# Inverse softmax sums spread over the partitions by DMA through DRAM instead of by selection matmuls

## The diff under test

`inverse_hi`, `inverse_lo`, `spread_inverse` and the constants `sel` (1024 KB) and `low_rows` go. After the reciprocal four DMAs store it to a DRAM tensor, eight copies of each row; then a DMA for each pair loads 256 KB into one of four tiles `inv_wide`, each row onto 64 partitions, each copy read by eight of them. These DMAs are issued by SyncE, in its order with the loads of x, the expert weights and the stores of x1. `scale_out` reads `inv_wide` from SBUF, one pair a period in periods 4 to 11, and the projection waits only for its own pair and for the bank. After the last batch the first five expert chunks (`up`, `activate`, `weigh_hidden`) are placed ahead of the scaling and projection, and the last `y_norm` and `residual` behind the seventh.

```diff
+    EARLY = 5
...
-    sel = sb("sel", [P, PAIRS, 2, P], F32R)
...
-    low_rows = sb("low_rows", [P, 1])
     neg_max = sb("neg_max", [P, 2, TT, P])
     max_rows = sb("max_rows", [P, 2, S], F32R)
     inv_sum = sb("inv_sum", [P, S // 2])
-    inv_hi = sb("inv_hi", [P, S // 2], F32R)
-    inv_split = sb("inv_split", [P, S // 2], F32R)
+    INV_RING, COPIES = 4, 8
+    inv_wide = sb("inv_wide", [P, INV_RING, S])
...
-    INV_HI = 1
-    SPREAD = 2
+    INVERSE = 1
+    SCALE = 4
...
-        sp.dma_start(sel_raw[:], sel_d).then_inc(const_loaded, 16)
...
+        def store_inverse(a):
+
+            sp.wait_ge(inv_done, a + 1)
+            for k in range(4):
+                rows = inv_sum[32 * k:32 * k + PAIRS, :].unsqueeze(1).to_broadcast([PAIRS, COPIES, S // 2])
+                sp.dma_start(inverse_dram[a, :, k // 2, :, (k % 2) * (S // 2):(k % 2 + 1) * (S // 2)], rows).then_inc(inv_stored, 16)
+
+        def load_inverse(a, pair):
+            n = a * PAIRS + pair
+            if pair == 0:
+                sp.wait_ge(inv_stored, 4 * 16 * (a + 1))
+            if n >= INV_RING:
+                sp.wait_ge(scaled, n - INV_RING + 1)
+            source = inverse_dram[a, pair].rearrange("j c s -> (j c) s").unsqueeze(1).to_broadcast([2 * COPIES, HD // COPIES, S])
+            sp.dma_start(inv_wide[:, n % INV_RING, :], source).then_inc(inv_loaded[pair], 16)
+
+        def inverses(a):
+            store_inverse(a)
+            for pair in range(PAIRS):
+                load_inverse(a, pair)
...
@@ -511,6 +518,9 @@
             if not left:
                 load_experts()
                 load_spread()
+            if not first:
+                inverses(b.const - 1)
+            if not left:
                 load_first_x1()
             if not first:
                 load_x_again(b.plus(-1))
@@ -526,6 +536,7 @@
         load_x(Batch(1))
         for b in range(NB):
             slot(Batch(b), left=NB - 1 - b, first=b == 0)
+        inverses(NB - 1)
...
@@ -823,20 +828,20 @@
         for b in range(NB):
             slot(b)
         y_norm(NB - 2)
-        inverse_hi(NB - 1)
         copy_out(NB * PAIRS - 1)
+        act.wait_ge(set_act2, 1)
+        act.wait_ge(set_dve2, 1)
+        for c in range(EARLY):
+            activate(Batch(0), c)
         for pair in range(PAIRS):
             out_hi(NB - 1, pair)
         copy_y(NB - 1)
-
-        act.wait_ge(set_act2, 1)
-        act.wait_ge(set_dve2, 1)
         for c in range(LEAD):
-            activate(Batch(0), c)
-            if c == 3:
-                y_norm(NB - 1)
+            if c >= EARLY:
+                activate(Batch(0), c)
             if c >= ROUND_LAG:
                 gate_hi(Batch(0), c - ROUND_LAG)
+        y_norm(NB - 1)
         slots(experts_slot)
...
@@ -912,19 +917,15 @@
 
         def inverse(a):
             dve.wait_ge(sums_done, (a + 1) * PAIRS)
+            if a > 0:
+                dve.wait_ge(inv_stored, 4 * 16 * a)
             nc.vector.reciprocal(inv_sum[:], ps_sum[:, 0:S // 2]).then_inc(inv_done, 1)
 
-        def inverse_lo(a):
-
-            dve.wait_ge(inv_hi_done, a + 1)
-            nc.vector.scalar_tensor_tensor(inv_split[:], inv_hi[:].bitcast(F32), low_rows[:, 0:1], inv_sum[:],
-                                           ALU.mult, ALU.add).then_inc(inv_lo_done, 1)
-
-        def scale_out(a, pair, alone=False):
+        def scale_out(a, pair):
             n = a * PAIRS + pair
-            dve.wait_ge(spread_done, n + 1)
+            dve.wait_ge(inv_loaded[pair], 16 * (a + 1))
             dve.wait_ge(o_copied, n + 1)
-            nc.vector.tensor_tensor(o_t[:, n % O_RING, :], o_t[:, n % O_RING, :], spread_bank(pair, alone), ALU.mult).then_inc(scaled, 1)
+            nc.vector.tensor_tensor(o_t[:, n % O_RING, :], o_t[:, n % O_RING, :], inv_wide[:, n % INV_RING, :], ALU.mult).then_inc(scaled, 1)
...
@@ -1088,21 +1089,17 @@
             last = b == NB - 1
             for r in range(PERIODS):
                 t = b * PERIODS + r
-                if b > 0 and spread_at(r - 1, 4) is not None:
-                    scale_out(b - 1, spread_at(r - 1, 4))
                 kind, c, n = job_at(t - 1, 3)
                 if kind == "turn":
                     stack_lo(c, n)
                 if kind == "x" and t > 0:
                     x_lo(c)
-                if b > 0 and r == INV_HI:
+                if b > 0 and r == INVERSE:
                     inverse(b - 1)
                 if r == Y_NORMED and b > 0:
                     y_stats(b - 1)
                 if last and r == A_SHIFT:
                     shift_logits(Batch(0))
-                if b > 0 and spread_at(r, 1) is not None:
-                    scale_out(b - 1, spread_at(r, 1))
                 kind, c, n = job_at(t, 1)
                 if kind == "proj" and not joint(b, r):
                     rope_products(c, n)
@@ -1112,8 +1109,8 @@
                     rope_products(c, n)
                 if t + AHEAD < ALL:
                     maxima(2 * (t + AHEAD) + 1)
-                if b > 0 and r == INV_HI:
-                    inverse_lo(b - 1)
+                if b > 0 and SCALE <= r < SCALE + PAIRS:
+                    scale_out(b - 1, r - SCALE)
...
+        dve.wait_ge(const_loaded, 4 * 16)
+        nc.vector.tensor_copy(sel_max[:], sel_max_raw[:]).then_inc(set_dve, 1)
...
@@ -1176,16 +1172,16 @@
             slot(b)
         residual(NB - 2)
         inverse(NB - 1)
-        inverse_lo(NB - 1)
+        for c in range(EARLY):
+            weigh_hidden(Batch(0), c)
         for pair in range(PAIRS):
-            scale_out(NB - 1, pair, alone=True)
+            scale_out(NB - 1, pair)
         y_stats(NB - 1)
-        for k in range(LEAD):
-            weigh_hidden(Batch(0), k)
-            if k == 0:
-                y_shift_of(NB - 1)
-            if k == 3:
-                residual(NB - 1)
+        weigh_hidden(Batch(0), EARLY)
+        y_shift_of(NB - 1)
+        for c in range(EARLY + 1, LEAD):
+            weigh_hidden(Batch(0), c)
+        residual(NB - 1)
         slots(experts_slot)
...
-        def spread_inverse(a, pair, alone=False):
-            if pair == 0:
-                pe.wait_ge(inv_lo_done, a + 1)
-                if not alone and a > 0:
-                    pe.wait_ge(x1_done, a)
-            elif not alone:
-                pe.wait_ge(scaled, a * PAIRS + pair)
-            elif pair >= 4:
-                pe.wait_ge(scaled, a * PAIRS + pair - 3)
-            bank = spread_bank(pair, alone)
-            for half in range(2):
-                last = mm(bank[:, half * (S // 2):(half + 1) * (S // 2)], sel[:, pair, half, :], inv_split[:], start=True, stop=True)
-            last.then_inc(spread_done, 1)
-
-        def project(a, pair, alone=False):
+        def project(a, pair):
             n = a * PAIRS + pair
-            if pair == 0 and not alone:
-                pe.wait_ge(scaled, a * PAIRS + PAIRS)
-            if pair == 0 and alone:
+            if pair == 0 and a > 0:
                 pe.wait_ge(x1_done, a)
             pe.wait_ge(o_low, n + 1)
...
@@ -1360,7 +1340,8 @@
             else:
                 wait_prep_free(t, 1)
                 if pair == 0:
-                    pe.wait_ge(scaled, at + PAIRS)
+                    if a > 0:
+                        pe.wait_ge(x1_done, a)
                 else:
                     pe.wait_ge(projected, at)
                 pe.wait_ge(o_low, at + 1)
...
@@ -1473,8 +1454,6 @@
                 t = b * PERIODS + r
                 scores_t(2 * t)
                 scores_t(2 * t + 1)
-                if b > 0 and spread_at(r, 1) is not None:
-                    spread_inverse(b - 1, spread_at(r, 1))
                 if b == NB - 1:
                     ahead(r, 1)
                 if joint(b, r):
...
@@ -1496,8 +1475,6 @@
                 prepare(t, 3)
                 if b > 0 and r == Y_COPY:
                     turn_y(b - 1)
-                if b > 0 and spread_at(r, 4) is not None:
-                    spread_inverse(b - 1, spread_at(r, 4))
                 if b == NB - 1:
                     ahead(r, 2)
...
@@ -1558,27 +1535,27 @@
         attend(ALL - 1)
         row_sums(ALL // 2 - 1)
         a = NB - 1
-        for pair in range(PAIRS + 3):
-            if pair >= 3:
-                project(a, pair - 3, alone=True)
-            if pair < PAIRS:
-                spread_inverse(a, pair, alone=True)
         pe.wait_ge(set_dve2, SET_DVE)
-        for k in range(LEAD):
-            if k == 2:
-                turn_y(a)
-            up(Batch(0), k)
+        pe.wait_ge(inv_done, NB)
+        for c in range(EARLY):
+            up(Batch(0), c)
+        for pair in range(PAIRS):
+            project(a, pair)
+        for c in range(EARLY, LEAD):
+            up(Batch(0), c)
+        turn_y(a)
         slots(experts_slot)
         turn_ye(Batch(NB - 1))
...
+    inverse_dram = nc.dram_tensor("inverse_sums", (x.shape[0], NQ // 2, 2, 8, x.shape[1]), F32, kind="Internal").ap()
```

(36 more changed lines are left out.)

## What the kernel has to compute

```python
x = x + layernorm(attention(layernorm(x)))      # x: 16 x 512 x 128 f32
x = x + layernorm(moe(layernorm(x)))

# attention: 16 query heads, 4 key/value heads, head size 64, LoRA rank 8, rotary
q, k, v = [(x @ W.T + x @ A.T @ B.T * 2) for each of q, k, v]
attn = softmax(q @ k.T * HD ** -0.5)            # 512 x 512 for each head
out  = attn @ v                                 # 512 x 64 for each head
y    = out @ Wo.T + out @ oA.T @ oB.T * 2

# moe: 64 experts of 128 -> 32 -> 128, top 8 by softmax of a router, silu,
# and 2 shared experts of 128 -> 256 -> 128
```

## Where the time went without the edit

| what | before |
|---|---|
| time, median of 3 runs | 2458.05 us |
| time of the profiled execution, and its span | 2457.3 us, 2455.2 us |
| PE (TensorE) busy | 2331.7 us, 95% of the span |
| DVE, ACT, POOL busy | 1643.9, 1287.1, 1830.9 us |
| chain of work that ended last, by engine | PE 80%, ACT 10%, DVE 4%, issue 4%, POOL 2% |
| in it, the line of the selection matmuls, L1334 | 1% |
| selection matmuls in the slots | 240 of 128x256, the last at 1782.8 us |
| exponential, ACT L673 | 512, mean 1026 ns |
| `scale_out`, DVE L927 | 120 in the slots, mean 686 ns |
| DMA | 34.26 MB, mean 14 GB/s |
| 256 KB from issue to landing, median | load of x 3.1 us, store of x1 2.4 us |

### Profiler output for the unedited kernel

The page is one execution under the profiler, slowest core; times in us unless marked ns, Lnnn a source line. Parts: engine busy times, 40 slices in busy tenths (PEclk is TensorE's granted clock), DMA queues, the critical chain, the costliest instruction groups (busy, mean ns, idle before and its releaser), DMA issues.

```text
span 2455.2 us, 36888 instructions
## 1 busy us (share of the span) xinstructions
PE 2331.7 (95%) x13686; PEld 1402.4 (57%) x13686; DVE 1643.9 (67%) x2755; ACT 1287.1 (52%) x1851; POOL 1830.9 (75%) x1350
## 2 busy tenths in 40 slices
PE   7799999999999999999999999999987899999998
PEld 5445555555555555555555555555445777787776
DVE  3656666665757666665757666665684777787775
ACT  1244444444444444444444444444444777777776
POOL 1477877777787877778787877777675777887787
PEclk9899999999999999999999999999998999999999
DMA  2000000000000000000000000000200000000000
GB/s 59 5 1 9 1 14 14 1 14 1 14 1 14 1 14 11 4 14 1 14 1 14 1 14 3 12 10 1 65 9 22 22 14 27 27 27 14 27 22 22
DMA packets 59422, 34.26 MB, mean 14 GB/s; under 512 B 4022, under 2 KB 58340, under 8 KB 58988
## 3 DMA queue, kind: packets, MB, share of 16 engines
q1 hardware_dynamic: 57452, 30.55, 4.4%
q10 hardware_dynamic: 1792, 1.36, 0.2%
HBM read 23.51 MB, written 8.39 MB: 13 GB/s over the span
## 4 chain that ended last, share of the span: by engine, by line
PE 80%; ACT 10%; DVE 4%; issue 4%; POOL 2%; DMA 0%; DVEq 0%; POOLq 0%; SPq 0%; ACTq 0%
PE ps_out L1307 19%; ACT probs L673 9%; PE ps_pair L1266 6%; PE ps_pair L1289 6%; PE ps_prep L1250 4%; PE ps_pair L1295 4%; PE ps_pair L1291 4%; PE ps_pair L1293 4%; PE ps_pair L1421 3%; PE ps_pair L1423 3%; PE ps_pair L1422 3%; PE ps_sum L1319 3%; PE ps_post L1372 2%; PE ps_prep L1272 2%; PE ps_post L1334 1%
## 5 line engine op out<-in xcount | busy, mean ns | idle before, releaser
L911 DVE TENSOR_REDUCE neg_max<-ps_pair 128x2 f32<-128x1024 f32 x512 | 608.7, 1218 | 258.7 <-PE ps_pair L1266 258.7
L673 ACT ACTIVATE probs<-ps_pair 128x1024 f32<-128x1024 f32 x512 | 501.6, 1026 | 213.0 <-PE ps_pair L1295 210.9
L598 POOL TENSOR_TENSOR gated_lo<-gated,gated_hi 128x512 fp32r<-128x512 f32 x320 | 416.3, 1321 | 113.5 <-ACT gated_hi L736 105.7
L1307 PE MATMUL ps_out<-probs,v_sb 128*64 128x512 f32 x2048 | 496.1, 605 | 0.0
L580 POOL TENSOR_TENSOR probs_sum<-probs_sum,probs 128x1024 f32<-128x1024 f32 x128 | 304.0, 2375 | 192.0 <-ACT probs L673 192.0
L576 POOL TENSOR_TENSOR probs_sum<-probs 128x1024 f32<-128x1024 f32 x128 | 303.9, 2374 | 162.8 <-ACT probs L673 162.8
L583 POOL TENSOR_TENSOR probs_sum<-probs_sum,probs 128x1024 f32<-128x1024 f32 x128 | 302.7, 2365 | 18.9 <-POOL probs_sum L580 0.9
L1266 PE MATMUL ps_pair<-k_pair,q_block 64*128 64x512 f32 x1024 | 221.0, 466 | 38.9 <-ACT probs L673 32.1
L1307 PEld LDWEIGHTS ps_out<-probs,v_sb 128*64 128x64 f32 x2048 | 124.3, 136 | 220.4 <-issue 220.2
L683 ACT ACTIVATE o_t<-ps_out 128x512 f32<-128x512 f32 x128 | 76.4, 597 | 311.1 <-PE ps_out L1307 311.1
L1289 PE MATMUL ps_pair<-q_block,k_pair 64*128 64x512 f32 x1024 | 230.4, 446 | 8.2 <-DVE neg_max L911 8.2
(11 more groups left out here) (210 smaller groups left out, 4710.3 us busy)
## 6 DMA issues: line engine op xcount, KB each, us to landing
x_in<-in_L_attn_x_dram SPq DMA_DIRECT2D x16, 256.0 KB, 3.1
x_again<-in_L_attn_x_dram SPq DMA_DIRECT2D x16, 256.0 KB, 3.6
x_after_attention<-y_t SPq DMA_DIRECT2D x16, 256.0 KB, 2.4
x_in<-x_after_attention SPq DMA_DIRECT2D x16, 256.0 KB, 3.2
xe_again<-x_after_attention SPq DMA_DIRECT2D x16, 256.0 KB, 3.4
out_dram<-out_sb SPq DMA_DIRECT2D x16, 256.0 KB, 2.4
sel_raw<-const_sel_dram SPq DMA_DIRECT2D x1, 1024.0 KB, 7.6
spread_raw<-const_spread_dram SPq DMA_DIRECT2D x1, 1024.0 KB, 7.6
```

What stands on the lines that cost most here:

```text
L598: nc.gpsimd.tensor_tensor(gated_lo[:, g % SPLITS, :], gated[:, g % GATED, :], gated_hi[:, g % SPLITS, :].bitcast(F32), ALU.subtract).then_ ...
L673: nc.scalar.activation(probs[:, s % 4, :, :], ps_pair[s % 2][:], ACT.Exp).then_inc(exp_done, 1)
L911: nc.vector.reduce_max(neg_max[:, group % 2, qt, pair % GP:P:HD], ps_pair[i][:], AX_X, negate=True).then_inc(max_done, 1)
L1307: last = mm(ps_out[HD * j:HD * j + HD, :], v_sb[b % 2][:, kt, kv * HD:(kv + 1) * HD], probs[:, s % 4, j, :], start=(kt == 0), stop=(kt == ...
```

## Timing with the edit

Run time stayed within half a per cent, down by 0.33%.

The changed kernel takes 2449.47 us, the median of 8 runs (2447.97 to 2451.10), against 2458.25 us before. The ratio is 0.9967, with a 95% interval of 0.9956 to 0.9978: faster by 0.33%, 8.8 us, where 30 us were forecast, and outside the forecast range of 2411 to 2443 us.

A forecast was written before the change was run, and what follows sets the result against it. The prediction took PE to bound the attention slots. Selections -36 us (40 less 4 for exponentials), last slot +8, tail about 0 and start -2 summed to -30 us, 2428 us, with a range of 2411 to 2443 us.

The forecast's parts named there:

- PE bounds the slots, and 240 selections go at no cost to it: Attention slots: PE is 95% busy with 80% of the chain; 240 selection matmuls go and nothing is put on PE.
- A pair of selections is worth 0.35 us beside the projection of x and 0.41 us at a period's end: Attention slots: 3 x 0.35 and 4 x 0.41, 2.7 us a slot, 40 us in 15 slots, less 4 us for exponentials.
- One pair of the eight gains nothing: Period without a projection: PE waits 0.33 us for the exponential right behind the pair, and would wait longer without it.
- The scaling's move from a PSUM to an SBUF operand: Scaling on VectorE in the slots: the prediction gave no term for its new operand.
- In the inner slots the round trip is hidden: 14 slots: reciprocal made in period 1, first used in period 4, periods of 7.1 us; store 2.4 us, load 3.1 us.
- In the last slot the expert weights delay the inverses and cost 8 us: Last slot: expert weights go first on the queue, inverses land some 8 us late, VectorE and PE stop: +8 us, once.
- The tail costs about nothing, because five expert chunks fill the round trip: Tail of attention: it gets a round trip, but five expert chunks run in it: about 0.
- The start saves 2 us: Start of the kernel: it loses a load of 1024 KB and a copy: -2 us.
- Late inverses in every slot as the way to the slower side: Store and loads queue on SyncE: 4 us of stall in each of 15 slots, about 2478 us; chance of slower 0.05.

## Looking back

### Why the prediction was wrong

The kernel became 8.8 us faster and not 30. The main cause: the gain of the removed selection matmuls was taken to be the time that they held PE, and the price of the new operand was taken to be nothing. An inner slot of attention became 0.96 us shorter, not 2.4. Of the missing 1.4 us, 0.5 is the second SBUF input of the scaling: with a one-input instruction of the same length in its place, and all DMAs kept, an inner slot fell from 109.87 to 109.37 us and the kernel from 2449.5 to 2440.0 us. The other 0.9 us is the value of the selections: even with one input a slot was only 1.47 us shorter than before (110.84 us). There PE's busy time had fallen by 2.2 us a slot and not by 2.7, and 0.8 us of that had come back as waits, where the prediction had taken off 0.3.

Point by point:

- *PE bounds the slots, and 240 selections go at no cost to it.* Right in direction. PE's busy time fell by 31.4 us in the whole kernel, and the kernel became faster.
- *A pair of selections is worth 0.35 us beside the projection of x and 0.41 us at a period's end, 2.7 us a slot, less 4 us in all for exponentials.* This is the term that failed first. Beside the projection of x 0.09 and 0.19 us were left in the two periods read: PE reaches the next matmuls earlier, the group that needs the exponential of its own scores then took 0.89 instead of 0.73 us in the first of them, and the first matmul of the projection took 0.11 us longer. At a period's end 0.22 us were saved behind transposes and 0.44 behind row sums. Four periods gained 1.58 us, not 2.7. With a one-input scaling, so without the cost of the operand, PE's busy time in the 14 inner slots fell by 31.4 us, its wait for the exponential grew from 26.7 to 32.6 us, and its wait for `o_lo` from 0.3 to 6.1 us. The latter was not foreseen at all: in period 6 PE now reaches the first projection before GpSimd is through with the sums that stand ahead of `o_lo`. A sign of the former stood in the trace before: PE already waited 108 times for the exponential in the slots.
- *One pair of the eight gains nothing, since PE waits for the exponential there.* Right in the slot read: scores to attention took 4.34 us before and after. The same argument should have been put to the other three at that place.
- *The scaling's move from a PSUM to an SBUF operand.* The prediction has no term for it, and that is its second failure. With two inputs in SBUF the scaling and GpSimd's instructions hold each other up: 1251 ns instead of 686 on average, 2.03 us in a case where it began during a sum. `o_lo` went from 1288 to 1509 ns, and PE, which needs it for the projection, waited 20.0 us for it in the inner slots instead of 0.3. With one input the wait was 6.1 us. Between the profiled executions that came to 11 us in all the slots, 7.0 in the inner ones and 4.1 in the last (9.5 us between the medians). Put into the kernel before, where the scaling stands elsewhere, the second input alone cost 17 us.
- *In the inner slots the round trip is hidden.* Right: with stores and loads taken out, the 14 inner slots took 1529.9 us instead of 1529.8 with one input, and 1536.9 instead of 1536.8 with two. The Trainium skill, SBUF — State Buffer, section "SBUF: two separate sides", has DMAs and compute instructions on separate ports that do not slow each other; these two pairs of runs agree.
- *In the last slot the expert weights delay the inverses and cost 8 us.* Wrong. In the changed kernel's last slot the loads were issued from 1757.3 us and the first scaling ran at 1761.4 us without a wait, 21.7 us after the reciprocal; the prediction had placed it some 16 us after. The slot became 1.6 us longer instead of the 5.6 us that the sum implied (8 less 2.4), and with one input it was 2.5 us shorter than before. With stores and loads taken out it did not become shorter by more than 0.6 us. So most of its loss is the operand's as well.
- *The tail costs about nothing, because five expert chunks fill the round trip.* Wrong by 5.5 us. From the last reciprocal to the statistics of y the kernel took 7.9 us longer, and the experts gave back 2.4. VectorE waits 9.1 us for the round trip where nothing fills it, and the chunks take the same 9.1 us, ahead of the scaling in VectorE's order, but shorten what follows by little. With chunks late and the round trip kept, tail and experts took 609.4 us, with chunks early and no round trip 610.2, with neither 604.2, and in the changed kernel 609.0 (603.5 before the change). Filling the wait did not pay, as the chain through scaling, split and projection of the last batch was delayed either way.
- *The start saves 2 us.* Not seen in the two profiles compared (202.91 and 202.95 us to the first reciprocal), and not excluded: in five more profiles with the changed start it took 199.5 to 202.4 us, in one more with the old start 202.8.
- *Late inverses in every slot as the way to the slower side.* It did not happen; VectorE waited 0.6 us for loads in all, after the last batch.

The sum by stretches: inner slots -13.4, last slot +1.6, tail and experts +5.5, which is the 6.3 us between the profiles (8.8 us between the medians). Against the forecast of 30 us, the inner slots fell short by 20.5, the tail by 5.5 and the start by 2, and the last slot did better by 4. Two things stay open. How the 0.5 us a slot by which PE's busy time fell too little is shared between the exponential and slower first matmuls was read in one slot only. And the place of the scaling, one pair a period in periods 4 to 11, was not varied in the changed kernel, so how much its cost depends on the place is known only from the 17 us above.

### What to carry to other kernels

A removed instruction on the busiest engine is worth only what remains until that engine meets its next wait; read the wait behind each of its places, and compare start to start and not durations. Moving an operand from PSUM to SBUF changes which engines an instruction meets: here a VectorE instruction with two SBUF inputs beside a busy GpSimd cost both, and PE that waited for them. Work put into a wait pays only if it shortens what follows, and if it does not itself stand ahead of the chain that was waiting.

### What the runs showed of the hardware

- A 128x512 f32 product on VectorE with both inputs in SBUF took 0.68 us alone and 2.03 us when it began during a GpSimd sum; GpSimd's own 1.27 us instruction took 1.75 behind it. With one input in PSUM the product took at most 0.69 us in the slots, and a one-input reduction over an axis of one element, as long (674 ns), showed none of it.
- Reciprocal to first use over DRAM, four stores of 64 KB and a load of 256 KB, took 9.1 us where nothing stood between: 5.8 us from the first store's issue to the first load's, 3.3 us for the load. The median landing times before the change, 2.4 us for a store and 3.1 us for a load of 256 KB, add up to 5.5.
- The stores and loads of the inverses, 37 MB in the whole kernel, kept the DMA engines busy for 11% of the inner slots' time instead of 3%. Without them the sum of the 14 slots, over 1500 us, stayed within 0.2 us.
